# Four chained image blocks on one core: loads at the front, a Toeplitz strip in two parts, new engine orders

**Profiler page.** One profiled execution on the slowest core, in us unless ns is written; L12 is line 12 of the kernel. 1 busy time (PEld: TensorE's weight loads), 2 busy tenths in 40 slices (PEclk: granted clock), 3 DMA queues, 4 the chain that ended last, 5 costly groups with the idle time before them and its releaser, 6 DMA issues. The chain is left out here.

```text
span 210.6 us, 3260 instructions
## 1 busy us (share of the span) xinstructions
PE 175.1 (83%) x860; PEld 121.0 (57%) x860; DVE 174.3 (83%) x440; ACT 121.6 (58%) x267; POOL 86.0 (41%) x172
## 2 busy tenths in 40 slices
PE   2895299888978999999899988899898998978262
PEld 1551273644643588489688556759595685943120
DVE  5594378275899798978999999999799998988992
ACT  3253036877889997947848959242657544245510
POOL 7626014144164315334657486765315457202000
PEclk9999755998899999999999999999999999999757
DMA  5349500010000101001000010010000010101002
GB/s 159 113 48 229 124 12 12 3 27 19 6 14 14 25 3 25 2 3 25 2 3 12 0 37 3 0 39 26 15 0 3 0 37 0 42 0 37 0 0 75
DMA packets 8273, 6.29 MB, mean 30 GB/s; under 512 B 6080, under 2 KB 6848, under 8 KB 8160
## 3 DMA queue, kind: packets, MB, share of 16 engines
q1 hardware_dynamic: 8256, 6.09, 11.9%
HBM read 2.94 MB, written 1.57 MB: 21 GB/s over the span
## 5 line engine op out<-in xcount | busy, mean ns | idle before, releaser
L480 PE MATMUL bank<-xw,bumps 128*128 128x192 f32 x256 | 44.7, 328 | 0.0
L480 PEld LDWEIGHTS bank<-xw,bumps 128*128 128x128 f32 x256 | 41.8, 190 | 3.8 <-issue 3.5
L1085 POOL TENSOR_TENSOR msq<-moments 96x2 f32<-96x2 f32 x24 | 6.8, 281 | 43.7 <-DVE moments L1270 43.7
L1096 POOL TENSOR_TENSOR ln_rstd<-ln_var,weights 128x4 f32<-128x4 f32 x8 | 8.9, 1111 | 29.9 <-ACT squared L786 29.9
L1481 DVE SCALAR_TENSOR_TENSOR bank<-above,weights,bank 112x512 f32<-112x512 f32 x24 | 18.0, 751 | 0.7
L1132 POOL TENSOR_TENSOR xw<-x_pix,weights 128x384 f32<-128x384 f32 x16 | 16.0, 1026 | 6.3 <-ACT x_pix L847 6.3
L1481 DVE SCALAR_TENSOR_TENSOR bank<-below,weights,bank 112x512 f32<-112x512 f32 x24 | 18.0, 751 | 0.5
L1256 DVE BATCH_NORM_STATS2 stats<-x 96x6 f32<-96x256 f32 x48 | 17.7, 410 | 0.2
L1089 POOL TENSOR_TENSOR rstd<-gvar,weights 96x2 f32<-96x2 f32 x24 | 16.7, 696 | 1.9
L517 PE MATMUL bank<-prod,weights 128*128 128x512 f32 x16 | 9.8, 699 | 7.0 <-DVE prod L1487 7.0
L393 PEld LDWEIGHTS bank<-weights,v_hs 96*128 96x128 f32 x64 | 9.6, 228 | 6.3 <-issue 4.5
(11 more groups left out here) (171 smaller groups left out, 450.8 us busy)
## 6 DMA issues: line engine op xcount, KB each, us to landing
out_channels<-x_out SPq DMA_DIRECT2D x8, 192.0 KB, 2.1
x_all<-x_channels SPq DMA_DIRECT2D x1, 768.0 KB, 8.6
weights<-weights_packed SPq DMA_DIRECT2D x1, 709.0 KB, 8.9
lines<-strip SPq DMA_DIRECT2D x4, 128.0 KB, 3.9
x_all<-x_channels SPq DMA_DIRECT2D x2, 192.0 KB, 3.9
x_all<-x_channels SPq DMA_DIRECT2D x1, 384.0 KB, 5.2
weights<-weights_packed SPq DMA_DIRECT2D x1, 338.0 KB, 4.6
seq<-gu_col SPq DMA_DIRECT2D x8, 32.0 KB, 2.0
```

The costliest lines, as they stand in the source:

```text
L480: last = mm(p_conv[co][:, 0:NP * C], bumps[:, n, q:q + P8, :].rearrange("p a b -> p (a b)"), xw[j % 2][:, n, ci, :, :].rearrange("p a b -> ...
L1096: tt(ln_rstd[:, :], ln_var[:, :], w("mhalf")[:, 0:2 * NP], ALU.pow).then_inc(s["ln_rstd_done"], 1)
```

**Timings so far.**

| | us |
|---|---|
| median of 3 runs | 211.67 (211.45 to 212.18) |
| the profiled execution | 212.42 |
| its span, first to last instruction | 210.6 |
| DVE busy | 174.3 |
| PE busy | 175.1 |
| ACT busy | 121.6 |
| POOL busy | 86.0 |
| mean granted clock of PE, full speed is 1 | 0.937 |

**Task.**

```python
x = x + _L0_conv_ref(_gn(x), ...)   # row and column state recurrences, gated
x = x + _L1_conv_ref(_gn(x), ...)   # maximum over rolled neighbours, 1x1 product, gelu
x = x + _L2_conv_ref(_gn(x), ...)   # 11x11 depthwise convolution with a kernel made from four bumps
x = x + _L3_conv_ref(_gn(x), ...)   # 1x1 product, 8x8 patch spectrum, 3x3 taps, gelu gate, 1x1 product
```

```python
A = jnp.diag(a) + (U @ V.T).T
def step(h, gu_t):
    h = h @ A + gu_t
    return (h, h)
```

**Change tried.** On SP, the late weights and x of pairs 4 to 7 are issued with the other loads, ahead of the wait for the strip. The four copies of lines get a semaphore each, and `toeplitz()` waits for each before it reorders it. The strip is made in two parts: the middle block first, then the first eight powers from `pw_a` in SBUF, then the last seven, for which one half is copied out of PSUM and the other is read in PSUM. In the setup PE multiplies the last powers ahead of the two small weight products, with two products of zeros (160 and 64 columns) around them in place of one of 128 columns behind. The bump tables are split into `bump_axes()` and `bump_tables()`.

The lists of all four computing engines are put in a new order, and some steps change their engine. Away from DVE go `order_rows(1)`, `add_h1_bias(2)`, `copy_v2_pixels(1)`, `copy_states(6)`, `copy_convolved(0, 1)`, `normalise3(5)`, `normalise3(6)` and, net, two `weigh_pixels`; to DVE come `add_h1_bias(0)`, `add_v0(0)`, `copy_h1(0)`, `copy_t_pixels(0)` and `copy_convolved(1, 6)`. The weighs and `add_h1_bias(2)` go to POOL, the rest to ACT; `add_v0(0)` and `add_h1_bias(0)` came from POOL. Of the 512-column products of zeros 8 are left of 13: four of seven up to the scan of pair 2, none of three from there to `norm_means(3, 7)`, and four in the tail behind it, where three stood.

```diff
             load_x(2, 4, "x_third")
+            load_weights("late", None)
+            load_x(4, PAIRS, "x_rest")
             sp.wait_ge(s["strip_done"], 1)
...
-                    sp.dma_start(lines[:, m, half, :], rows).then_inc(s["lines_loaded"], 16)
-            load_weights("late", None)
...
+                    sp.dma_start(lines[:, m, half, :], rows).then_inc(s[f"lines_{m}{half}"], 16)
...
             to_blocks(0)
-            load_x_rest()
...
             powers(2)
+            keep_clock_short(160)
+            powers(3)
+            keep_clock_short(64)
             pe.wait_ge(s["weights_in"], 16)
...
-            powers(3)
-            keep_clock_short()
             project(0)
...
             first_norm_means(1, 2)
-            keep_clock(2)
+            keep_clock(1)
             first_norm_means(2, 4)
-            keep_clock(1)
+            layer_norm_products(1)
             scan(0)
-            layer_norm_products(1)
             project(1)
             keep_clock(1)
+            transpose_h1(0)
             spread_filter()
-            keep_clock(1)
-            transpose_h1(0)
             change0(0)
...
-            keep_clock_between(1, 3)
             from_spectrum(1)
...
             order_rows(0)
+            normalise0(1)
+            layer_norm_variance(1)
+            copy_states(0)
+            normalise0(2)
+            gates_and_inputs(1)
             gelu_h1(0)
...
-            add_v0(0)
+            block1_deviation()
+            first_norm_factors(1, 2)
             layer_norm_factors(0)
...
             powers(4)
-            powers(8)
+            link(tt(strip[:, 15, :], w("id32", 0, 32)[:, 0:S], w("id32", 0, 32)[:, S:2 * S], ALU.add))
+            ts(strip[:, 15, :], strip[:, 15, :], 2.0, None, ALU.mult)
+            dve.wait_ge(s["powers_done"], 8)
+            tt(strip[:, 16:24, :], pw_a[:, 0:8, 0:S], pw_a[:, 0:8, S:2 * S], ALU.add)
+            tt(strip[:, 14:6:-1, :], pw_a[:, 0:8, 0:S], pw_a[:, 0:8, S:2 * S], ALU.add)
+            dve.wait_ge(s["setup_pe"], got + 1)
+            last_powers = bank[4][0:32, 0:7 * 32].rearrange("p (a b) -> p a b", a=7)
+            copy(pw_b[:, 0:7, 0:S], last_powers[:, :, S:2 * S]).then_inc(s["powers_done"], 1)
             dve.wait_ge(s["powers_done"], 9)
...
+            tt(strip[:, 24:31, :], last_powers[:, :, 0:S], pw_b[:, 0:7, 0:S], ALU.add)
+            tt(strip[:, 6::-1, :], last_powers[:, :, 0:S], pw_b[:, 0:7, 0:S], ALU.add).then_inc(s["strip_done"], 1)
...
             def toeplitz():
-                dve.wait_ge(s["lines_loaded"], 64)
                 for m in range(2):
                     for half in range(2):
+                        dve.wait_ge(s[f"lines_{m}{half}"], 16)
...
             first_norm_statistics(2, 4)
+            first_norm_moments(2, 4)
             layer_norm_h1(0)
             toeplitz()
-            first_norm_moments(2, 4)
+            add_h1_bias(0)
+            bump_axes()
+            layer_norm_h1(1)
             bump_tables()
-            layer_norm_h1(1)
             gated_inputs(1)
+            copy_h1(0)
+            add_v0(0)
             add_h1_bias(1)
...
-            normalise3(5)
```

More of the change, by code:

```diff
@@ L582, in _ @@
             transpose_h1(2)
+            scan(3)
             block1_centre(0)
-            scan(3)
             gate_product(2)
@@ L637, in _ @@
             norm_means(3, 1)
+            scan(7)
             layer_norm_products(7)
-            scan(7)
             norm_means(1, 5)
@@ L921, in _ @@
             copy_h1(2)
+            copy_states(3)
+            place_row_states(2)
+            normalise0(4)
+            tanh_gate0(2)
             gelu_h1(3)
-            normalise0(4)
-            place_row_states(2)
-            copy_states(3)
-            tanh_gate0(2)
             normalise0(5)
@@ L1585, in bump_tables @@
                     last = stt(ay[:, n, :], aya[:, n, :], nrinv[:, n:n + 1], w("oney"), ALU.mult, ALU.add)
-                link(last)
+                last.then_inc(s["axes_ready"], 1)
+            def bump_tables():
+                graw = xw[0][:, :, :, :, :].rearrange("p a b c d -> p (a b c d)").rearrange(
+                    "p (a b c) -> p a b c", a=NPT, b=WIN)
+                dve.wait_ge(s["axes_ready"], 1)
                 for n in range(NPT):
@@ L1613, in _ @@
             block1_weights()
-            keep_filter()
+            copy_h1(1)
             copy_states(1)
-            copy_h1(1)
             gate0(0)
-            add_h1_bias(2)
             add_block0(0)
             gated_inputs(3)
-            add_v0(3)
             norm_statistics(1, 0)
@@ L1624, in _ @@
             layer_norm_h1(3)
+            add_v0(3)
             norm_moments(1, 0)
+            keep_filter()
             add_h1_bias(3)
@@ L1690, in _ @@
             max_horizontal(3)
+            max_vertical(3)
             norm_squares(3, 0)
-            gated_inputs(7)
-            gate0(4)
-            max_vertical(3)
-            add_block0(4)
-            norm_moments(3, 0)
-            max_neighbours(3)
-            copy_states(6)
-            norm_moments(2, 2)
-            copy_convolved(0, 1)
-            norm_statistics(1, 4)
-            add_block1(3)
-            gate0(5)
+            max_neighbours(3)
+            gate0(4)
+            norm_moments(3, 0)
+            norm_squares(2, 2)
+            add_block0(4)
+            norm_moments(2, 2)
+            add_block1(3)
+            norm_statistics(1, 4)
+            norm_statistics(2, 3)
+            gate0(5)
+            gated_inputs(7)
             norm_squares(1, 4)
@@ L1714, in _ @@
             norm_statistics(3, 1)
+            layer_norm_h1(6)
             tap3(0, 0)
@@ L1717, in _ @@
             tap3(1, 0)
-            layer_norm_h1(6)
             tap3(2, 0)
@@ L1729, in _ @@
             tap3(6, 0)
+            layer_norm_h1(7)
+            tap3(7, 0)
             max_neighbours(4)
-            tap3(7, 0)
             norm_moments(2, 3)
@@ L1742, in _ @@
             tap3(0, 1)
-            layer_norm_h1(7)
             tap3(1, 1)
@@ L1753, in _ @@
             tap3(6, 1)
+            norm_squares(2, 4)
+            gate0(6)
             tap3(7, 1)
-            gate0(6)
-            norm_squares(2, 4)
+            norm_moments(2, 4)
             tap3(0, 2)
-            norm_moments(2, 4)
+            gate3(1)
             tap3(1, 2)
```

314 lines of the change are left out of this document (148 added, 166 removed).

**Estimate beforehand.** Bound by a front waiting on SP's load order, then a body with DVE close to its limit and PE near it. Front -9.4, body -1.2, clock +1.0 gave -9.6: 202.8 against the profiled execution, 202.1 us median; range 197.0 to 209.5.

**Outcome.** Change in run time: -4.4%.

The changed kernel takes 204.27 us in the median of four runs (201.79 to 208.4), the kernel before 211.93 beside it (211.45 to 212.46). The ratio is 0.956, 95% interval 0.948 to 0.965. Some executions of a kernel are longer, at a lower clock; the ratios, and the medians from here on, leave those out, the ranges do not. By that count the changed kernel has 202.70 here (two runs of four), 9.2 us less than before, and on a second chip 203.97 (six runs) against 210.19, 6.2 us less, ratio 0.969 (0.957 to 0.980). The forecast was 202.1, a gain of 9.6: right in direction and inside its range, 2.2 us short against the 204.27, 0.6 against the 202.70. The profiled execution took 203.61 us, its span is 201.8.

What follows compares the result with a forecast made beforehand.

Steps and rivals of the forecast that it cites:

- The loads: Front: issued earlier, late weights land near 10, the rest at 12.9; DVE's 4.52 us wait before the reciprocal goes whole.
- my walk through the new order: From first scan to first gate: DVE's steps in the new order put gate0(0) at 36.0, a gain of 9.4.
- It rests on a PE at full clock in 19 to 36 us: Front: condition for the 9.4 gain; PE should have full clock there, as its longest wait is gone.
- The step that fell short: Scan to first gate: the two zero products taken out gain nothing, since PE has room there.
- The strip and lines: Setup: strip in two parts ready at 10.2 instead of 11.8, toep near 18.7; earlier strip mostly hidden, priced at nothing.
- The body, -1.2: After the first gate: steps changing engine take 2.97 us from DVE, of which 1.2 us was taken as gain.
- The collision that I set against it: Body: weighs moved to POOL can return as DVE waits, two times 1.03 less 1.10, a loss of 1.0.
- "Clock in the body", +1.0: Body: three zero products fall out; none to two more stretches at 0.50 cost 0 to 3.3 us, taken as +1.0.
- my own signs of being wrong: Scan waiting for toep beyond 19.5, 0.50 in 19 to 36, body DVE waits over 18 us, clock below 1.0 in 60 to 180.

Runs made afterwards that it cites:

- zeros in the tail: Changed kernel with the front's three and body's three products of zeros put back, plus three more in the last stretch; 203.16 us, ratio 0.963.
- the old strip's version: Changed kernel with the strip built as before, in one part, and the reordering waiting for all four lines at once; 204.03 us, ratio 0.970.
- the body's zeros: Changed kernel with three products of zeros put back in the body, where the kernel before has them; 202.24 us (2 of 6 runs), ratio 0.962.
- the loads alone: Kernel before with only the late weights and the rest of the input issued ahead of the strip's lines; 202.47 us, ratio 0.963.
- all zeros: Changed kernel with the front's three and the body's three products of zeros put back; 201.98 us, ratio 0.960.
- new front with old body: Changed kernel's setup and orders up to the first gates, then the orders and body zeros of the kernel before; 206.60 us, ratio 0.980.

**Why the prediction held, and where it fell short.**

**The loads: right, and enough by themselves.** No DVE wait before the reciprocal, the row half landing in 2.0 us, the scan at 19.11 (forecast 18.8), the copy of pair 0 done at 26.83 (26.9), `layer_norm_h1(2)` at 31.13 (31.5), the gate at 35.33 (36.0): the main chain came in step by step, and that was no luck. The late weights landed at 12.0, not near 10, and the rest of the input at 15.4, not 12.9; one POOL step paid 1.75 us for it, off the path. What I hadn't said is that the loads bring this gain in the old order too: my walk through the new order gave the right gate for a front that needs no new order.

**"It rests on a PE at full clock in 19 to 36 us": half wrong, with little harm in this execution.** The clock came back at 25.65. Until then DVE was at the bump tables, so the slow products cost the first gate little: with the front's zeros the gate stands at 35.33 and 34.76. That the sentence named the right condition shows where the half clock lies elsewhere: from 26.7 to 40.5 in the profile with zeros in the tail, whose gate is at 40.50. In the old order it shows too: 16.0, 18.6 and 20.5 us from scan to gate.

**The step that fell short** is the sentence behind it: that the zero products taken out of the front gain nothing, since PE has room. That they gain nothing is true; I didn't ask what taking them out costs. Putting three back gives 2.6 us less than the old strip's version on the same chip. With the body's zeros in both it is only 0.3 (202.24 of two runs, 201.98), so the size rests on the one pair. They bring the full clock up near 17 instead of 25.65, and in two of three profiles they keep it over the first gate.

**The strip and lines: right.** Ready at 9.75 (10.2), priced at nothing, and no run shows it worth anything.

**The body, -1.2: of the right sign, its size not settled.** The new orders bring 2.6 us behind the new front, on one chip (206.60 to 203.97), and 0.9 behind the early loads, which is not clear of the noise (202.47 to 201.56). The profiles alone wouldn't have told: the body is 1.2 us longer than before in the changed kernel, and 1.3 longer with the loads alone, whose profiled execution (204.16) lies 1.7 above its median; with all zeros it is 162.8, as before. The collision that I set against it did not grow: the longest statistics step on DVE is 0.18 us now (1.275 in the earlier trace rows), in both profiles with the new body that I looked at, and still 1.275 with the loads alone. By the rule of the Trainium skill, "SBUF — State Buffer", section "Who interferes with whom", the two weighs moved to POOL would have cost 1.0 by the prediction's estimate. The trace agrees with the rule once: one of DVE's 14 weighs took 0.82 us beside two of POOL's, which took 2.28 together; the median of DVE's stayed at 0.55. As a price for this change 1.0 was too high. DVE's and POOL's timeline of the changed kernel:

```profile
91.08 0.82 DVE L1448 TENSOR_TENSOR xw<-x_pix,weights 128x384 f32<-128x384 f32 x1
...
90.48 2.28 POOL L1128 TENSOR_TENSOR xw<-x_pix,weights 128x384 f32<-128x384 f32 x2 [2.92 <-ACT x_pix L840]
```

**"Clock in the body", +1.0: the stretches came, for another cause.** Two of 3.4 us at 0.50 are new in the profile, near 36 and near 131, the top of my none to two; the three removed products don't bring the second, since the clock falls there with them as well. What the two cost was not measured. That the forecast's median lies near the measured one is in this part luck: together with the body's -1.2 I had -0.2, and the profile shows 1.2 given back. Of my own signs of being wrong three showed: half clock after 19, a clock below 1.0 between 60 and 180, DVE waits of 18.8 us where I had set 18. They did not take the gain.

**The account**, on the one chip where its steps ran side by side: before 210.19; the two loads -7.7 (202.47); the new front and strip, without three of the front's zeros, +4.1 (206.60); the new body, its own zeros taken out, -2.6 (203.97). Together -6.2. With the front's zeros back the new front costs nothing (201.42, and 201.56 with the old one). The terms aren't independent: with new front and body but without the front's zeros, the loads are worth 5.6 us (209.64 to 204.03, with the old strip, on one chip). There the gate moves by 9.7 us, but with the loads late the body starts at full clock and takes 162.2 us, not 164.0. The lowest medians are the changed kernel with three lines of zeros put back in its front, 201.42 us, and the kernel before with only the loads moved and the new body, 201.56. Their lead over the changed kernel is shown through its old-strip version on their chip (ratio 0.970 against 0.960); the changed kernel itself had 0.956 and 0.969 on two others.

What stays open is why the clock falls near 36 in one front and not in the other, at nearly the same PE load (8.72 us busy of 10.24 in the changed kernel, 8.44 with the loads alone). What the profiles show is the wait in front of it. In all five with the early loads in which PE waits 1.0 to 1.1 us for DVE's copy of `h` (the changed kernel twice, new front with old body, old strip, body's zeros back), the clock falls at 36 to 37. In five of the six in which a product of zeros fills that wait, it stays full there; in the sixth, with zeros in the tail, it had fallen at 26.7 already. The wait alone isn't enough: with the loads put back it is there, at 1.02 us, and the clock stays. Whether the third product alone would do was not run. Open too is why one front order has its half clock for 3.4 us in one execution and for 17 in another.

**What to carry to other kernels.**

When engines stand waiting for a transfer, look first at what the queue holds in front of it: two loads moved a few lines up were worth more than everything else here together, and a new order drawn up for the stretch behind them hid that. Here they gave 7.7 us alone and 6.2 with the rest. Price products of zeros by what runs behind them: ask at which clock PE meets its next dense stretch without them, and which wait of PE they fill, not whether PE has room. And before a large reordering is credited with a gain, run the one-line part of it alone.

**What the runs showed of the hardware.**

A wait at the start was paid twice: the same front order took 16.0, 18.6 or 20.5 us from its scan to its first gate, as the half clock lasted for none of it, till about 32 or till 37 us. Three products of zeros in the front went with a full clock from 36 to 48 us in the profiled execution (0.57 in the mean with the old body behind the same front without them), but in another kernel with the same front the clock fell at 26.7 all the same. One near 130, behind two waits of PE, did not keep the clock. In the last stretch three more moved the half clock from 187 to 194 us (all zeros) to the end.

The clock fell behind waits of PE of about 1 us: 1.0 to 1.1 us in the five profiles in which it fell at 36 to 37.

The granted clock of a window is no record before its first change: the windows print 1.00 for 19 to 25.65 us of the changed kernel, in which a product of zeros took 1.91 us against 1.02 later. The length of an instruction of known shape is what tells there.
